# The opening of a decoder layer on eight cores: order of head projections, context transposes, weight transfers and exponentials

## Chip, cores and metric

The kernel runs on the 8 cores of one Trainium2 chip. Each core runs the same program on its own data and no core waits for another. The time is device microseconds of the slowest core.

## The reference

Three post-norm sublayers over x (4 x 256 tokens, width 128), in float32. Each core computes 128 of the 1024 output tokens.

```
x = layernorm(x + self_attention(x))      # 8 heads of 128, rotary q and k, causal mask, wq wk wv wo
x = layernorm(x + cross_attention(x, c))  # 16 heads of 64, context c of 512 tokens, layernorm of x and c,
                                          # rotary keys, scores clipped to +-11 before the softmax
x = layernorm(x + block(x))               # 16 heads of 8, causal; then 8 experts (512 wide, gelu), top 2
```

In the self-attention:

```
q, k, v = x wq, x wk, x wv;  q, k = rope(q), rope(k)
s = q k' / 128 - 1e30 [i < j];  p = softmax(s);  o = p v;  out = sum over heads of o wo
```

## The kernel before

The program is written by engine, each engine's instructions in the order of its block, with semaphores between engines. Nothing reorders them: an instruction that waits holds all that stands behind it on its engine.

**Self-attention, in a loop over steps k.** Head u passes through these places:

- `head_rows(u)` (L483, TensorE): projects q and k of the head, four instructions of the profile, into the PSUM bank `ROWS_BANK[u]` = (1, 0, 6, 1, 0, 1, 0, 1). It waits for its weights (`in_aw`) and, where an earlier head used the bank, for that head's rotation (`a_rot`). Heads 0 and 1 have a weight transfer each; heads 2 and 3 share the transfer `in_aw[2]`, which `aw_part(1)` issues.
- Rotation (L993, L998, VectorE): three products with cosines and sines from PSUM into `rot`; then a sum (L1219, GpSimd) counts `a_sum`.
- `head_scores(u)` (L463, L464, TensorE): q k' into bank 3 or 4, after `a_sum`.
- Mask and negative maximum (L982, VectorE), needing the constants; exponentials (L834, ScalarE) with row sums; reciprocal (L1007) and scaling to `prob` (L1012, VectorE).
- Transposes of the probabilities (L505, TensorE) with the identity out of the constants, copied by ScalarE (L842), then values and output in one product (L515), summed over heads in one bank.

VectorE's step k holds, in order: mask and maximum of head k-2, rotation of head k, reciprocal and scaling of head k-2. After the last head, `total` gets the residual (L1022), and the layer norm follows.

**Woven in is the preparation of the cross-attention.** The context is normalised (L819, ScalarE), transposed by TensorE with the identity (L496, into bank `CB` = 2), and copied by ScalarE to `cT` (L823, needs `vec`) and its rounded high part `cT_hi` (L826). `high_xw(c)` (L793) makes high parts of the key and value weights, GpSimd the low parts `cT_lo` (L1223) and `xw_lo` (L1228); `kv_tile` (L110 to L112) multiplies high and low parts in three products. `value_output_weights(g)` (L451) multiplies wv with wo for four heads, copied by ScalarE (L811).

**Queues.** SyncE issues the transfers one after another: xT, weights of head 0, of head 1, `const` (identity, mask), `vec`, weights of heads 2 and 3, then value-output weights and the rest. ScalarE's queue brings the context, the cosines and the sines. `keep_clock` (L117) issues matmuls on zeros whose result no one reads; `IDLE_ROPE` is 2.

The order on TensorE ahead of the loop is written out by hand, and within the loop the table `ROWS` says at which step k the projection of which head goes.

Of the kernel before, what the change touches and what calls it, by code (L numbers as in the profile page):

```python
# [27 lines left out]
ACT = mybir.ActivationFunctionType  # L28
# [3 lines left out]
P = 128  # L32
D = 128
B, S = 4, 256
NT = S // P
SC = 512
CT = SC // P
AH = 8
# [43 lines left out]
def packed(a, name, lo=0, hi=None):  # L82

    hi = PACK_W[name] if hi is None else hi
    return a["pack"][:, PACK_AT[name] + lo:PACK_AT[name] + hi]
# [7 lines left out]
def build(nc, ctx, a, out):  # L93
# [9 lines left out]
    PS = ctx.enter_context(nc.psum_tensor("PS", [P, 8, 512], F32))  # L103

    def bank(i):
        return PS[:, i, :]
# [7 lines left out]
    def keep_clock(pe, n, o):  # L114

        for _ in range(n):
            pe.matmul(o, idle[:, 0:P], idle[:], start=True, stop=True)  # L117
# [4 lines left out]
    ident = const[:, C_ID:C_ID + P]  # L122
# [196 lines left out]


    ROWS_BANK = (1, 0, 6, 1, 0, 1, 0, 1)
    ROWS = {1: 3, 4: 5, 5: 6, 6: 7}

    JOINED = 2

# [36 lines left out]
    with nc.Block() as block:  # L362

        @block.sync
        def _(sp):
            sp.dma_start(xT[:], packed(a, "xT")).then_inc(in_xT, 16)

            def aw_head(u):
                cs = slice(u * 256, u * 256 + 256)
                sp.dma_start(aw[:, cs], packed(a, f"a_w{u}")).then_inc(in_aw[u], 16)  # L370

            def aw_part(c):
                sp.dma_start(aw[:, c * 512:(c + 1) * 512], packed(a, f"a_w{c + 1}")).then_inc(in_aw[c + 1], 16)

            def xw_part(c):
                cs = slice(c * 512, c * 512 + 512)
                sp.dma_start(xw[:, cs], packed(a, "x_w", cs.start, cs.stop)).then_inc(in_xw[c], 16)

            def wvo_part(g):
                sp.dma_start(arena_a[:, 2048 + 1024 * g:3072 + 1024 * g], packed(a, f"a_wvo{g}")).then_inc(in_wvo[g], 16)  # L380

            aw_head(0)
            aw_head(1)
            sp.dma_start(const[:], packed(a, "const")).then_inc(in_const, 16)
            sp.dma_start(vec[:], packed(a, "vec")).then_inc(in_vec, 16)
            aw_part(1)
            wvo_part(0)
            xw_part(0)
            aw_part(2)
            xw_part(1)  # L390
            aw_part(3)
            wvo_part(1)
            sp.dma_start(x_cos[:], packed(a, "x_cos")).then_inc(in_cs, 16)
            sp.dma_start(x_sin[:], packed(a, "x_sin")).then_inc(in_cs, 16)
            xw_part(2)
            xw_part(3)
            sp.dma_start(xwq[:], packed(a, "x_w", 2048, 3072)).then_inc(in_late, 16)
            sp.dma_start(x_tok[:].rearrange("p t d -> p (t d)"), packed(a, "x_tok")).then_inc(in_xtok, 16)
            sp.dma_start(rows[:].rearrange("p t d -> p (t d)"), packed(a, "rows")).then_inc(in_late, 16)
            sp.dma_start(x_wo[:].rearrange("p u d -> p (u d)"), packed(a, "x_wo")).then_inc(in_late, 16)  # L400
            sp.dma_start(f_wqk[:], packed(a, "f_wqk")).then_inc(in_late, 16)
            sp.dma_start(f_wv[:], packed(a, "f_wv")).then_inc(in_late, 16)
            sp.dma_start(f_wo[:], packed(a, "f_wo")).then_inc(in_late, 16)
            sp.dma_start(gate_w[:], packed(a, "gate_w")).then_inc(in_late, 16)
            sp.dma_start(fc2_b[:], a["fc2_b"]).then_inc(in_late, 16)

            sp.wait_ge(a_PV, AH)
            for e in range(E):
                sp.dma_start(experts[:, e, :], a["experts"][e]).then_inc(in_ex, 16)
            sp.wait_ge(ln_o.out, 1)  # L410
            sp.dma_start(out, y_out[:, 0, :]).then_inc(out_done, 16)
            sp.wait_ge(out_done, 16)

        @block.tensor
        def _(pe):
# [30 lines left out]
            def value_output_weights(g):  # L446

                pe.wait_ge(in_wvo[g], 16)
                wait(pe, a_vsb, 2 * g)
                for j in range(4):  # L450
                    last = pe.matmul(PS[:, WV, j * P:(j + 1) * P], awvo[:, g, 0, j, :], awvo[:, g, 1, j, :],  # L451
                                     start=True, stop=True)
                last.then_inc(a_W, 1)
# [33 lines left out]
            head_rows(1)  # L487
            keep_clock(pe, IDLE_ROPE, bank(CB))
            head_rows(2)
            keep_clock(pe, IDLE_ROPE, bank(CB))  # L490
            for k in range(1, AH + 4):
                if k == 1:
                    head_scores(0)
                    pe.wait_ge(ln_c.out, CT)
                    for t in range(CT):
                        last = pe.transpose(PS[:, CB, t * P:(t + 1) * P], ctx_tok[:, t, :], ident)  # L496
                    last.then_inc(c_T, 1)
                if k in ROWS:
                    head_rows(ROWS[k])
                u = k - 3  # L500
                if 0 <= u < AH:
                    pe.wait_ge(a_prob, 2 * u + 2)
                    wait(pe, a_pT, u)
                    for j in range(3):
                        last = pe.transpose(PS[:, PT, j * P:(j + 1) * P],  # L505
                                            prob[:, u % 2, j * P:(j + 1) * P], ident)
                    last.then_inc(a_PT, 1)
                u = k - 4
                if 0 <= u < AH:
                    pe.wait_ge(a_pT, u + 1)  # L510
                    pe.wait_ge(a_rot, 3)
                    pe.wait_ge(a_vsb, 2 * (u // 4) + 2)
                    hs = slice(u * D, (u + 1) * D)
                    for j, (i, t) in enumerate(((0, 0), (0, 1), (1, 1))):
                        last = pe.matmul(PS[:, YB, i * D:(i + 1) * D], pT[:, u % 2, j * P:(j + 1) * P],  # L515
                                         v_sb[:, t, hs], start=(u == 0 and j == 0),
                                         stop=(u == AH - 1 and j > 0), skip_group_check=True)
                    last.then_inc(a_PV, 1)
                if k in (3, 6, 7):
                    head_values(k // 6, k % 6 % 3)  # L520
                if k in KV_MID:
                    kv_tile(KV_MID[k])
                u = k - 1
                if 1 <= u < AH:
                    head_scores(u)
                if k == 2:
                    value_output_weights(0)
                    head_rows(4)
                if k == 3:
                    head_values(0, 1)  # L530
                if k == 4:
                    value_output_weights(1)
                if k in KV_END:
                    kv_tile(KV_END[k])


            YB, QB, SB = 0, 1, 3
# [243 lines left out]
        def _(act):  # L781
# [8 lines left out]
            def high_xw(c):  # L790
                cs = slice(XW_CHUNKS[c], XW_CHUNKS[c] + 512)
                act.wait_ge(in_xw[XW_CHUNKS[c] // 512], 16)
                act.copy(xw_hi[:, cs], xw[:, cs]).then_inc(x_whi, 1)  # L793
# [30 lines left out]
                           scale=vec[:, V_CTX:V_CTX + 1]).then_inc(c_act, 1)  # L824
            act.wait_ge(c_act, 1)
            act.copy(cT_hi[:], cT[:]).then_inc(c_hi, 1)  # L826
            high_xw(0)
            for k in range(2, AH + 3):
                u = k - 2
                if 0 <= u < AH:  # L830
                    act.wait_ge(a_max, u + 1)
                    for i in range(2):
                        cols = slice(S * i, S + P * i)
                        act.activation(PS[:, SB + u % 2, cols], PS[:, SB + u % 2, cols], ACT.Exp,  # L834
                                       bias=nmax[:, u % 2, i:i + 1], scale=-1.0,
                                       accum_out=den[:, u % 2, i:i + 1])\
                           .then_inc(a_exp, 1)
                u = k - 3
                if 0 <= u < AH:
                    act.wait_ge(a_PT, u + 1)  # L840
                    wait(act, a_PV, u - 1)
                    act.copy(pT[:, u % 2, :], PS[:, PT, 0:3 * P]).then_inc(a_pT, 1)  # L842
                if k == 4:
                    wvo_copy(1)
                if k in (3, 6, 7):
                    value_copy(k // 6, k % 6 % 3)
                if k == 2:
                    wvo_copy(0)
                if k in KV_MID:
                    kv_out(KV_MID[k])  # L850
                if k == 3:
                    value_copy(0, 1)
                if k in KV_END:
                    kv_out(KV_END[k])
                if xw_step(k) is not None:
                    high_xw(xw_step(k))
# [533 lines left out]
```

## Time and profile before

| | us |
|---|---|
| Median of 3 runs (lowest, highest) | 137.65 (137.12, 137.66) |
| The profiled execution | 137.33 |
| Its span, slowest core (2) | 135.5 |
| Spans of the cores | 134.8 to 135.5 |

| Engine (core 2) | busy, us | share of the span |
|---|---|---|
| TensorE matmul | 123.8 | 91% |
| VectorE | 88.5 | 65% |
| GpSimd | 79.5 | 59% |
| ScalarE | 69.8 | 52% |

Shares are averages over the whole span, in which the three sublayers follow one another; the change touches the first of them. Matmuls are pipelined and their ends modelled, so of TensorE the starts are read: the start of the next group less the start of one is the queue time of that one.

### The profile page before, as it was taken

How to read it: one execution, taken by the hardware profiler on the slowest of the kernel's cores; microseconds unless marked ns; L12 is line 12 of the kernel's file. 1: busy time of each engine (PE TensorE's matmuls, PEld its weight loads, DVE VectorE, ACT ScalarE, POOL GpSimd, SP SyncE). 2: the span in 40 equal slices, each digit the busy share in tenths (PEclk: the TensorE clock that was granted, in tenths of full speed). 3: DMA queues.
4: the chain of work that ended last, by engine and by line, in shares of the span. 5: the costliest groups of instructions: out<-in, count | busy, mean ns of one | idle time of the engine just before them, and what ended most of it. 6: DMA issues, size and time to landing. Idle time of an engine off the chain costs nothing.

```text
span 135.5 us, 3087 instructions; the slowest of 8 cores (134.8 to 135.5 us)
## 1 busy us (share of the span) xinstructions
PE 123.8 (91%) x1150; PEld 89.5 (66%) x1154; DVE 88.5 (65%) x229; ACT 69.8 (52%) x173; POOL 79.5 (59%) x86
## 2 busy tenths in 40 slices
PE   6878899999999988999999999989888999999980
PEld 2347768997788667567657756645655665699970
DVE  0367899989787746427869867664289872376331
ACT  3040868674873528553552550500398976377640
POOL 3037665999999798899699699934303421020001
PEclk9999999999999999999999999999999999999997
DMA  3899999930000698950000000000000000000000
GB/s 83 169 281 278 294 284 317 286 110 0 2 2 5 227 262 249 306 194 15 0 0 5 0 5 0 0 5 0 0 2 0 5 0 0 0 7 0 0 0 19
DMA packets 5342, 11.56 MB, mean 85 GB/s; under 512 B 848, under 2 KB 2256, under 8 KB 5328
## 3 DMA queue, kind: packets, MB, share of 16 engines
q1 hardware_dynamic: 4896, 10.85, 27.3%
q10 hardware_dynamic: 432, 0.52, 1.6%
q8 instruction: 9, 0.15, 0.4%
q14 instruction: 5, 0.04, 0.1%
HBM read 11.31 MB, written 0.07 MB: 84 GB/s over the span
## 4 chain that ended last, share of the span: by engine, by line
PE 51%; DVE 15%; issue 12%; POOL 8%; DMA 6%; ACT 5%; SPq 2%; POOLq 0%; DVEq 0%; ACTq 0%
PE PS L575 7%; PE PS L618 7%; DMA arena_a<-in_pack 6%; PE PS L515 4%; DVE xrd L1039 4%; PE PS L631 3%; POOL kT L1199 3%; POOL kT L1197 3%; PE PS L483 3%; PE PS L472 3%; PE PS L463 2%; PE PS L505 2%; ACT arena_x L914 2%; DVE f_st L1076 2%; PE PS L690 2%
## 5 line engine op out<-in xcount | busy, mean ns | idle before, releaser
L884 ACT ACTIVATE arena_x<-PS 128x1024 f32<-128x1024 f32 x16 | 15.5, 1023 | 16.7 <-PE PS L575 16.7
L1035 DVE TENSOR_SCALAR arena_x<-arena_x 128x1024 f32<-128x1024 f32 x16 | 15.3, 979 | 10.6 <-ACT arena_x L884 10.6
L575 PE MATMUL PS<-qS,kT 32*128 32x256 f32 x256 | 16.1, 387 | 0.7 <-POOL kT L1199 0.3
L618 PE MATMUL PS<-arena_x,xv 128*32 128x256 f32 x256 | 15.4, 381 | 0.4 <-DVE arena_x L1035 0.4
L575 PEld LDWEIGHTS PS<-qS,kT 32*128 32x128 f32 x256 | 12.6, 184 | 4.2 <-issue 3.1
L117 PE MATMUL PS<-idle 128*128 128x512 bf16 x49 | 13.8, 413 | 1.4 <-POOL idle L1202 1.3
L1219 POOL TENSOR_TENSOR arena_a<-arena_a 128x512 f32<-128x512 f32 x8 | 10.2, 1279 | 4.1 <-DVE arena_a L998 4.1
L618 PEld LDWEIGHTS PS<-arena_x,xv 128*32 128x32 f32 x256 | 8.0, 110 | 6.6 <-DVE arena_x L1035 1.2
L952 ACT ACTIVATE k_t<-PS,arena_a 128x128 f32<-128x128 f32 x32 | 9.1, 369 | 5.2 <-PE PS L762 5.2
L1252 POOL TENSOR_TENSOR xs_b<-arena_x 128x512 f32<-128x512 f32 x6 | 9.7, 1633 | 3.5 <-DVE arena_x L1035 3.5
L1252 POOL TENSOR_TENSOR xs<-arena_x 128x512 f32<-128x512 f32 x8 | 11.3, 1432 | 0.6 <-DVE arena_x L1035 0.6
L998 DVE TENSOR_TENSOR arena_a<-PS,arena_a 64x512 f32<-64x512 f32 x16 | 11.0, 688 | 0.2
L483 PE MATMUL PS<-xT,arena_a 128*128 128x256 f32 x32 | 8.4, 386 | 1.7 <-DMA arena_a<-in_pack 1.7
L117 PEld LDWEIGHTS PS<-idle 128*128 128x128 bf16 x53 | 5.5, 106 | 6.7 <-issue 1.9
L1039 DVE RECIPROCAL xrd<-PS 128x256 f32<-128x256 f32 x4 | 7.0, 1757 | 4.3 <-PE PS L590 1.8
L762 PE MATMUL PS<-nT,arena_a 128*128 128x128 f32 x64 | 8.6, 278 | 0.0
L1283 POOL TENSOR_TENSOR frc<-fden,minus 128x4 f32<-128x4 f32 x3 | 3.0, 1011 | 9.1 <-ACT arena_x L914 9.1
L775 PE MATMUL PS<-arena_a,k_t 128*128 128x128 f32 x64 | 8.3, 275 | 0.0
L244 POOL TENSOR_TENSOR lno_r<-lno_mv,half 128x1 f32<-128x1 f32 x1 | 0.6, 550 | 12.9 <-DVE lno_mv L234 12.9
L483 PEld LDWEIGHTS PS<-xT,arena_a 128*128 128x128 f32 x32 | 5.7, 189 | 3.7 <-issue 3.0
L762 PEld LDWEIGHTS PS<-nT,arena_a 128*128 128x128 f32 x64 | 7.8, 192 | 0.4 <-ACT nT L946 0.4
L914 ACT ACTIVATE arena_x<-PS,fmx 128x256 f32<-128x256 f32 x16 | 7.5, 488 | 0.5 <-DVE fmx L1084 0.4
(174 smaller groups left out, 288.3 us busy)
## 6 DMA issues: line engine op xcount, KB each, us to landing
arena_a<-in_experts SPq DMA_DIRECT2D x8, 514.0 KB, 8.8
arena_a<-in_pack SPq DMA_DIRECT2D x2, 512.0 KB, 9.2
arena_x<-in_pack SPq DMA_DIRECT2D x4, 256.0 KB, 10.5
arena_a<-in_pack SPq DMA_DIRECT2D x3, 256.0 KB, 9.0
xwq<-in_pack SPq DMA_DIRECT2D x1, 512.0 KB, 11.6
x_wo<-in_pack SPq DMA_DIRECT2D x1, 512.0 KB, 12.5
f_wqk<-in_pack SPq DMA_DIRECT2D x1, 512.0 KB, 13.1
fc_b<-in_fc_b SPq DMA_DIRECT2D x1, 512.0 KB, 13.8
```

Of the source, the lines that this page charges most:

```text
L117: pe.matmul(o, idle[:, 0:P], idle[:], start=True, stop=True)
L483: last = pe.matmul(PS[:, ROWS_BANK[u], j * S:(j + 1) * S], aw[:, ws], xT[:], start=True, stop=True)
L575: last = pe.matmul(PS[:, SB + i, c * S:(c + 1) * S], kT[r, n, part, ks], qS[r, n % 2, part * S:(part + 1) * S], start=(part == 0), stop=(p ...
L618: last = pe.matmul(PS[32 * i:32 * i + 32, out_bank(n), part * S:(part + 1) * S], xv[:, 2 * j + c, 4 * n + i, part, :], xp[:, s % 2, i, c, ...
L762: last = pe.matmul(PS[:, HB + k % 2, f * P:(f + 1) * P], experts[:, k, W1 + f * P:W1 + (f + 1) * P], nT[:], start=True, stop=True)
L884: act.activation(xp[:, s % 2, 2 * m:2 * m + 2, :, :].rearrange("p i c n -> p (i c n)"), PS[:, SB + 2 * m:SB + 2 * m + 2, :].rearrange("p a ...
L914: act.activation(fs[:, g % 2, hh, :], PS[:, SB + hh, 0:S], ACT.Exp, bias=fmx[:, g % 2, hh:hh + 1], scale=-1.0, accum_out=fden[:, g, hh:hh ...
L998: last = dve.tensor_tensor(rot[to, u % 2, 1, :].rearrange(both, w=2), raw[fr, :].rearrange(both, w=2), a_rope[fr, 1, :].unsqueeze(1).to_br ...
L1035: dve.tensor_scalar(p, p, CLIP_LO, CLIP_HI, ALU.max, ALU.min).then_inc(x_clip, 1)
L1039: dve.reciprocal(xrd[:], PS[:, QB, 0:S]).then_inc(x_rd, 1)
L1219: pool.tensor_tensor(rot[:, k % 2, 0, :], rot[:, k % 2, 0, :], rot[:, k % 2, 1, :], ALU.add)\
L1252: pool.tensor_tensor(to, xp[:, s % 2, hs, 0, :], xp[:, s % 2, hs, 1, :], ALU.add).then_inc(x_s2, 1)
```

## The change

Head 3's projection moves from step 1 of the loop to a place right behind head 2's, ahead of the first scores, in place of two idle matmuls. The four context transposes move ahead of the first scores too, and now wait for the constants by name. `value_output_weights(0)` moves from step 2, behind head 1's scores, to step 1, ahead of them. SyncE issues the weights of heads 2 and 3 ahead of `const` and `vec`. ScalarE computes head 0's exponentials ahead of the first `high_xw` (L793) and behind the copies of the context. Nothing is computed otherwise.

```diff
--- before.py
+++ after.py
@@ -319,7 +319,7 @@
 
 
     ROWS_BANK = (1, 0, 6, 1, 0, 1, 0, 1)
-    ROWS = {1: 3, 4: 5, 5: 6, 6: 7}
+    ROWS = {4: 5, 5: 6, 6: 7}
 
     JOINED = 2
 
@@ -381,9 +381,9 @@
 
             aw_head(0)
             aw_head(1)
+            aw_part(1)
             sp.dma_start(const[:], packed(a, "const")).then_inc(in_const, 16)
             sp.dma_start(vec[:], packed(a, "vec")).then_inc(in_vec, 16)
-            aw_part(1)
             wvo_part(0)
             xw_part(0)
             aw_part(2)
@@ -487,14 +487,16 @@
             head_rows(1)
             keep_clock(pe, IDLE_ROPE, bank(CB))
             head_rows(2)
-            keep_clock(pe, IDLE_ROPE, bank(CB))
+            head_rows(3)
+            pe.wait_ge(in_const, 16)
+            pe.wait_ge(ln_c.out, CT)
+            for t in range(CT):
+                last = pe.transpose(PS[:, CB, t * P:(t + 1) * P], ctx_tok[:, t, :], ident)
+            last.then_inc(c_T, 1)
             for k in range(1, AH + 4):
                 if k == 1:
                     head_scores(0)
-                    pe.wait_ge(ln_c.out, CT)
-                    for t in range(CT):
-                        last = pe.transpose(PS[:, CB, t * P:(t + 1) * P], ctx_tok[:, t, :], ident)
-                    last.then_inc(c_T, 1)
+                    value_output_weights(0)
                 if k in ROWS:
                     head_rows(ROWS[k])
                 u = k - 3
@@ -524,7 +526,6 @@
                 if 1 <= u < AH:
                     head_scores(u)
                 if k == 2:
-                    value_output_weights(0)
                     head_rows(4)
                 if k == 3:
                     head_values(0, 1)
@@ -824,17 +825,22 @@
                            scale=vec[:, V_CTX:V_CTX + 1]).then_inc(c_act, 1)
             act.wait_ge(c_act, 1)
             act.copy(cT_hi[:], cT[:]).then_inc(c_hi, 1)
+
+            def head_exp(u):
+                act.wait_ge(a_max, u + 1)
+                for i in range(2):
+                    cols = slice(S * i, S + P * i)
+                    act.activation(PS[:, SB + u % 2, cols], PS[:, SB + u % 2, cols], ACT.Exp,
+                                   bias=nmax[:, u % 2, i:i + 1], scale=-1.0,
+                                   accum_out=den[:, u % 2, i:i + 1])\
+                       .then_inc(a_exp, 1)
+
+            head_exp(0)
             high_xw(0)
             for k in range(2, AH + 3):
                 u = k - 2
-                if 0 <= u < AH:
-                    act.wait_ge(a_max, u + 1)
-                    for i in range(2):
-                        cols = slice(S * i, S + P * i)
-                        act.activation(PS[:, SB + u % 2, cols], PS[:, SB + u % 2, cols], ACT.Exp,
-                                       bias=nmax[:, u % 2, i:i + 1], scale=-1.0,
-                                       accum_out=den[:, u % 2, i:i + 1])\
-                           .then_inc(a_exp, 1)
+                if 1 <= u < AH:
+                    head_exp(u)
                 u = k - 3
                 if 0 <= u < AH:
                     act.wait_ge(a_PT, u + 1)
```

TensorE's queue at the opening, from the idle matmuls behind head 1's projection to the projection of head 4 (PS are PSUM banks; `xT,arena_a` is a head projection, `const,ctx_tok` a context transpose). Rows with - are of before, with + of the change; a line number in the changed kernel differs a little.

```order
 L117 MATMUL PS<-idle 128x512 x2
-L483 MATMUL PS<-xT,arena_a 128x256 x2
-L117 MATMUL PS<-idle 128x512 x2
-L463 MATMUL PS<-arena_a 128x256
-L464 MATMUL PS<-arena_a 128x128
-L496 MATMUL PS<-const,ctx_tok 128x128 x4
-L483 MATMUL PS<-xT,arena_a 128x256 x2
+L483 MATMUL PS<-xT,arena_a 128x256 x4
+L494 MATMUL PS<-const,ctx_tok 128x128 x4
 L463 MATMUL PS<-arena_a 128x256
 L464 MATMUL PS<-arena_a 128x128
 L451 MATMUL PS<-arena_a 128x128 x4
```

The scores of head 0 (first L463) stood behind the projections of heads 0 to 2; they now stand behind those of heads 0 to 3 and the context transposes.

SyncE's queue of transfers from its second row on (`arena_a` 128x256 are the weights of heads 0 and 1, 128x512 those of heads 2 and 3).

```order
 L366 DMA xT<-in_pack 128x256
 L370 DMA arena_a<-in_pack 128x256 x2
-L384 DMA const<-in_pack 128x394
-L385 DMA vec<-in_pack 128x16
 L373 DMA arena_a<-in_pack 128x512
+L385 DMA const<-in_pack 128x394
+L386 DMA vec<-in_pack 128x16
 L380 DMA arena_a<-in_pack 128x1024
```

Constants and vectors changed places with the weights of heads 2 and 3.

ScalarE's queue from the copy of the context on, before:

```order
L823 ACTIVATE cT<-PS,vec 128x512 [waits in_vec,c_T]
L826 CAST cT_hi<-cT 128x512 [waits c_act]
L793 CAST xw_hi<-arena_x 128x512 [waits in_xw0]
L834 ACTIVATE PS,den<-PS,nmax 128x256 [waits a_max]
L834 ACTIVATE PS,den<-PS,nmax 128x128
L811 COPY wvo<-PS 128x512 [waits a_W]
```

and with the change:

```order
L824 ACTIVATE cT<-PS,vec 128x512 [waits in_vec,c_T]
L827 CAST cT_hi<-cT 128x512 [waits c_act]
L833 ACTIVATE PS,den<-PS,nmax 128x256 [waits a_max]
L833 ACTIVATE PS,den<-PS,nmax 128x128
L794 CAST xw_hi<-arena_x 128x512 [waits in_xw0]
L812 COPY wvo<-PS 128x512 [waits a_W]
```

The exponentials of head 0 and the high part of the first weight chunk changed places.

## Rows read from the trace of the kernel before

**Rows 1.** The cores: span from first to last instruction, and granted TensorE clock.
```profile
core 0: 135.0 us, clock 1.000
...
core 2: 135.5 us, clock 0.994
```

**Rows 2.** Chain of waits of core 2, opening: start us, us, what.
```profile
3.06 7.51 DMA arena_a<-in_pack
...
13.36 0.79 ACT cT L823
14.17 0.62 ACT cT_hi L826
14.79 0.52 ACT xw_hi L793
15.31 0.82 ACT PS L834 x4
```

**Rows 3.** Timeline of core 2, TensorE: start, duration, engine, line, operation.
```profile
8.83 0.59 PE L117 MATMUL PS<-idle 128*128 128x512 bf16 x2
...
10.70 1.10 PE L483 MATMUL PS<-xT,arena_a 128*128 128x256 f32 x4 [1.27 <-DMA arena_a<-in_pack]
...
11.64 0.59 PE L117 MATMUL PS<-idle 128*128 128x512 bf16 x2
...
12.07 0.59 PE L463 MATMUL PS<-arena_a 128*128 128x256 f32 x2
...
12.72 0.60 PE L496 MATMUL PS<-const,ctx_tok 128*128 128x128 f32 x4
...
13.16 1.03 PE L483 MATMUL PS<-xT,arena_a 128*128 128x256 f32 x4
...
14.02 0.59 PE L463 MATMUL PS<-arena_a 128*128 128x256 f32 x2
...
17.16 0.55 PE L505 MATMUL PS<-const,arena_a 128*128 128x128 f32 x3 [0.56 <-DVE arena_a L1012]
```

**Rows 4.** Timeline of core 2, VectorE and GpSimd around head 0.
```profile
8.58 1.39 DVE L998 TENSOR_TENSOR arena_a<-PS,arena_a 64x512 f32<-64x512 f32 x2
...
10.04 1.27 POOL L1219 TENSOR_TENSOR arena_a<-arena_a 128x512 f32<-128x512 f32 x1 [2.01 <-DVE arena_a L998]
...
12.92 0.43 DVE L982 CUSTOM_DVE_ANT_0 PS<-PS,const 128x256 f32<-128x256 f32 x1 [0.83 <-PE PS L464]
...
13.59 0.69 DVE L993 TENSOR_TENSOR arena_a<-PS,arena_a 128x512 f32<-128x512 f32 x1
...
14.29 1.39 DVE L998 TENSOR_TENSOR arena_a<-PS,arena_a 64x512 f32<-64x512 f32 x2
...
16.16 0.17 DVE L1007 RECIPROCAL rden<-den 128x2 f32<-128x2 f32 x1 [0.48 <-ACT PS L834]
16.36 0.74 DVE L1012 TENSOR_SCALAR arena_a<-PS,rden 128x256 f32<-128x256 f32 x2
```

**Rows 5.** Issues on SyncE; constants' size, time to landing; a window, ending clock, DMA share, GB/s.
```profile
2.11 0.43 SPq L384 DMA_DIRECT2D const<-in_pack  x1
...
3.06 0.44 SPq L373 DMA_DIRECT2D arena_a<-in_pack  x1
...
const<-in_pack SPq DMA_DIRECT2D x1, 197.0 KB, 6.9
...
9.00:10.60 1.60, 0.42 (x2) 0.00 (x0) 1.55 (x3) 0.71 (x2) 0.56 (x1) 1.00 0.96 285
```

**Rows 6.** Timeline of core 0: mask, first transposes, end of the head loop.
```profile
12.45 0.43 DVE L982 CUSTOM_DVE_ANT_0 PS<-PS,const 128x256 f32<-128x256 f32 x1 [0.23 <-PE PS L464]
...
16.68 0.55 PE L505 MATMUL PS<-const,arena_a 128*128 128x128 f32 x3 [0.38 <-DVE arena_a L1012]
...
43.05 0.50 DVE L1022 TENSOR_TENSOR PS<-PS,x_tok 128x128 f32<-128x128 f32 x2 [0.60 <-PE PS L515]
```

**Rows 7.** Timeline of core 2: end of the head loop.
```profile
43.51 0.50 DVE L1022 TENSOR_TENSOR PS<-PS,x_tok 128x128 f32<-128x128 f32 x2 [0.59 <-PE PS L515]
```


## The prediction

> **What bounds the kernel now.** I read the cores first. Core 2 is the longest at 135.5 us, core 0 stands at 135.0, and the clock is at its higher level, 2.4 GHz, on nearly all of the span [rows 1]. The measure is the slowest core, so the sum is made on core 2, and core 0 serves as a control. Its profiled execution took 137.33 us, 1.83 over its span. The median of the three runs is 137.65, so 0.32 above it.
>
> Then the chain of waits for the opening: it leads from the landing of the weights of heads 2 and 3 into the TensorE queue, from there to ScalarE's context copies and head 0's exponentials [rows 2]. The timeline gives the engines' own rows [rows 3, 4]. VectorE is free at 12.09 (10.70 + 1.39, the second sine product of head 1), yet starts head 0's mask and maximum only at 12.92: 0.83 us idle for the scores. It finishes head 2's rotation at 15.68 (14.29 + 1.39) and takes the reciprocal only at 16.16: 0.48 idle for the exponentials. The first transposes of probabilities start at 17.16, having waited for VectorE 0.56 [rows 3].
>
> Last, what lies behind that point. On core 2 the head loop ends, seen as the residual sum L1022, at 43.51 [rows 7], 26.35 us after 17.16. On core 0 it ends at 43.05 after starting at 16.68 [rows 6]: 26.37. The two cores differ by 0.48 at the transposes, by 0.46 at the loop's end and by 0.5 in the span. So the stretch behind head 0's transposes is rigid, and **whatever moves their start moves the end by as much**. I call that start T, and the start of head 0's mask R.
>
> **The change part by part.**
>
> *The weight issue moves up.* The weights of heads 2 and 3 are issued at 3.06, and the constants at 2.11 [rows 5]. The change puts the weights in the constants' place, 0.95 earlier. They land now at 3.06 + 7.51 = 10.57 [rows 2]. Where they will land no row shows. Lower bound: where the constants land now, 2.11 + 6.9 = 9.0. Upper bound: 10.57 as before, if another thing than the queue's order held them. Between: 197 KB of constants and 8 KB of vectors, 0.2 MB, no longer go ahead. At 285 GB/s [rows 5] that is 0.72 us, so 9.85. By the issue alone it is 9.62. I take 9.62, since all that is ahead of them in SyncE's queue stays as it was.
>
> The Trainium skill, "DMA: Bandwidth & Descriptors", section on bandwidth, gives about 358 GB/s for a core when both cores of a memory domain stream. By that figure 0.2 MB are worth an estimated 0.57 us, and T would be 0.38 later than in my sum. The 285 GB/s of this trace are lower, and the measurement decides.
>
> *The constants and the vectors move back one place.* Constants and vectors together with the weights bring the same bytes by 10.57. The context transposes, which need the identity, start at 11.55 or later (below), and the context copy needs the vectors 0.64 after that. Cost nothing, covered by about 1.0 us. Without that cover each late microsecond would be one in T.
>
> *TensorE's queue ahead of the first scores.* Head 3's projection (L483), which stood behind the transposes, and the four context transposes (L496) now go before the scores, and two idle matmuls of 0.43 go away. Starts in the rows give the queue time of each [rows 3]: projection of a pair 11.64 - 10.70 = 0.94 after a wait, and 14.02 - 13.16 = 0.86 when queued; transposes 13.16 - 12.72 = 0.44; scores to the mask's start 12.92 - 12.07 = 0.85. Before: 0.94 + 0.43 + 0.85 = 2.22 from head 2's projection to R. After: 0.94 + 0.86 + 0.44 + 0.85 = 3.09. So the reordering alone costs 0.87, and the earlier landing must pay for it. Head 2 starts 0.13 after landing, at 9.75, and R = 9.75 + 3.09 = 12.84: **0.08 gained**.
>
> Other bounds of R lie lower. Head 3 uses the bank of head 0, so its projection waits for head 0's rotation, over at 8.58 + 1.39 = 9.97 [rows 4]; with 0.86 + 0.44 + 0.85 and 0.05 for the wait, R is at least 12.17. The idle matmuls ahead of head 2 start at 8.83 and hold the queue 0.43 [rows 3]; from 9.26, R is at least 12.35. The scores need head 0's sum on GpSimd, done at 10.04 + 1.27 = 11.31 [rows 4]; they would start at 11.99.
>
> *ScalarE: context copies and exponentials.* The transposes start at 11.55 now (9.75 + 0.94 + 0.86), and the copy cT follows 13.36 - 12.72 = 0.64 later, at 12.19. cT and cT_hi take 14.79 - 13.36 = 1.43, to 13.62 [rows 2]. The mask ends 0.67 after R, at 13.51, a little sooner. Exponentials (0.82) start there and end near 14.5. VectorE rotates head 2 until R + 0.67 + 2.09 = 15.60. They are in time by a microsecond: of the 0.48 idle 0.03 to 0.04 stays as the usual step, **0.44 gained**. Putting them ahead of xw_hi (0.52) adds nothing to this: in the old order they would end near 15.0, still before 15.60. What is late instead is the high part xw_hi, near 15.1; its low part on GpSimd (1.27) ends near 16.4, behind it head 2's sum near 17.7. Scores of head 2 are due 1.93 after T, at 18.6. That cover is 0.9 us.
>
> *Other moves.* Value-output weights (0.86, L451) and the scores of head 1 swap; GpSimd's sum for head 1 is done near 13.4, and all of it is over long before T. It costs nothing: what hides it is VectorE's 3.8 us from R to T, without which the swap would show with up to 0.86.
>
> *The sum.* From R to T VectorE needs, by [rows 4]: mask 13.59 - 12.92 = 0.67, rotation 15.68 - 13.59 = 2.09, step 0.04, reciprocal to scaling 0.20, scaling 0.74, release 0.06: 3.80. T = 12.84 + 3.80 = 16.64, against 17.16: **0.52 us earlier**. The profiled execution would take 137.33 - 0.52 = 136.81, the median 137.65 - 0.52 = 137.13. I forecast **137.0**, between the two. Core 0 gains less at R: there the mask waited only 0.23 [rows 6]; it keeps the 0.44 at the exponentials, and it starts 0.5 ahead of core 2.
>
> **The rivals.**
>
> *The weights land with the constants' old time.* Landing at 9.0, R reaches its bound of 12.35, T = 16.15, gain 1.01: 136.3 to 136.6. For it: the queue's order is all that separates the two. Against it: the piece is larger by a quarter (256 KB to 197), and the engines' queues are full (DMA share 0.96 in [rows 5]).
>
> *The weights don't land sooner.* Head 2 starts at 10.70 as now, the scores stand behind two more groups, R = 13.79, and T = 13.79 + 3.80 = 17.59: **slower by 0.43**, 137.8 to 138.1. The place is TensorE's queue ahead of L463, the price 0.87 less the 0.44 of the exponentials. It decides from a landing gain under 0.43 us on the slowest core. Against it speaks the constants' landing at 9.0, though landing times differ among cores: core 0's scores were held by less.
>
> *The clock falls.* Without the two idle matmuls and with work drawn forward, TensorE is done with head 4's projection near 15.0 and idles until T, some 1.6 us, where it was 0.56. The longest gap in the opening now, from 9.42 to 10.70, was 1.28 us [rows 3], and the clock stayed at 2.4 GHz. If the new gap brings it to 1.2 GHz, work from T to head 2's scores, 1.93 us of queue, takes twice that: 138.9. It decides from 1.2 us of such loss.
> The Trainium skill, "TensorE: Matmul & The Clock Gate", part 1, says that the throttled state is the default and activity releases it; that rule speaks against taking idle matmuls away. No row of this case shows a fall between working stretches.
>
> *The gain is absorbed.* Something of fixed time behind T, a landing or GpSimd, which is full for long stretches, swallows it: 137.3 to 137.7, no difference. The equal 26.35 and 26.37 of two cores speak against it.
>
> **How the numbers follow.** About 0.5%, 0.69 us, is what a measurement of this kernel can tell from no change. Forecast (gain 0.2 to 0.8 around 0.52): 0.50. Early landing: 0.25. No sooner landing: 0.10. Clock: 0.05. Absorbed: 0.10. The range leaves the clock out and goes from the early landing, 136.3, to the late one, 138.0. Faster by over 0.5%: the early landing and 0.15 of the forecast, 0.40. Slower by over 0.5%: the clock, 0.05, and 0.05 of the late landing where a core's is later still, 0.10. Within: 0.50.
>
> **What would show it.** Right: weights of heads 2 and 3 landing near 9.6; the mask of head 0 starting 12.5 to 12.9 and held by TensorE; no idle ahead of the reciprocal L1007; T near 16.6 and L1022 26.4 later. Wrong: the mask later than 13.3, a granted clock under 1.00 behind 15 us, idle time of TensorE inside the 26.4 us, or the context transposes waiting for the constants.

## The result, and the profile after

| | before | with the change |
|---|---|---|
| Median of 21 runs, us | 137.63 | 137.19 |
| Range of those compared, us | 137.12 to 137.69 | 136.98 to 137.29 |
| Mean of those compared, us | 137.47 | 137.17 |
| Profiled execution, us | 137.33 | 137.19 |
| Slowest core, its span | core 2, 135.5 | core 1, 135.4 |

The ratio of the executions is 0.9978, interval 0.9970 to 0.9986: 0.30 us faster (0.19 to 0.41). This is the difference of the means. The medians differ by more, 0.44, because the executions of before lie in two groups, nine from 137.12 to 137.47 and ten from 137.60 to 137.69, and the median falls into the upper one. Forecast was 137.0, a gain of 0.63 against the median of 137.63, or 0.52 by the sum. The direction is right and the size about half. In some executions the granted clock of one die or both falls to about 0.81 some 21 to 23 us into the span and the time grows to 152 to 154 us; the comparisons leave those out, and of `a_nodma`, `a_nodma2`, `a_nodma_idle12`, `a_nodma_idle12b` and `a_idle8`, where 30 of 31 executions were of that kind, only the opening is read, in which the clock column still stands at 1.00.

Two cores of the profiled execution with the change, span and granted clock:

```profile
core 1: 135.4 us, clock 0.993
core 2: 134.8 us, clock 1.000
```

Core 2, on which the sum was made, is 0.6 us below the slowest now. It gained more than forecast. Its timeline (start, duration, engine, line, operation):

```profile
7.10 2.17 PE L483 MATMUL PS<-xT,arena_a 128*128 128x256 f32 x8
...
8.17 0.69 DVE L999 TENSOR_TENSOR arena_a<-PS,arena_a 128x512 f32<-128x512 f32 x1 [2.67 <-PE PS L483]
...
9.54 1.97 PE L483 MATMUL PS<-xT,arena_a 128*128 128x256 f32 x8
...
12.64 0.43 DVE L988 CUSTOM_DVE_ANT_0 PS<-PS,const 128x256 f32<-128x256 f32 x1 [0.25 <-PE PS L464]
...
16.43 0.55 PE L507 MATMUL PS<-const,arena_a 128*128 128x128 f32 x3 [0.85 <-DVE arena_a L1018]
```

Head 2's projection starts at 9.54 (forecast 9.75), straight behind the two idle matmuls, the mask 3.10 later at 12.64 (12.84), and the transposes of head 0's probabilities, T, at 16.43 (16.64), 0.73 earlier than before [rows 3]. The slowest core is another one. Core 1, same view; the row that stands by itself is from the end of the head loop:

```profile
7.71 1.89 PE L483 MATMUL PS<-xT,arena_a 128*128 128x256 f32 x8
...
8.77 0.69 DVE L999 TENSOR_TENSOR arena_a<-PS,arena_a 128x512 f32<-128x512 f32 x1 [3.35 <-PE PS L483]
...
9.48 1.39 DVE L1004 TENSOR_TENSOR arena_a<-PS,arena_a 64x512 f32<-64x512 f32 x2
...
10.95 1.28 POOL L1225 TENSOR_TENSOR arena_a<-arena_a 128x512 f32<-128x512 f32 x1 [4.28 <-DVE arena_a L1004]
...
12.59 0.78 ACT L824 ACTIVATE cT<-PS,vec 128x512 f32<-128x512 f32 x1 [4.24 <-PE PS L494]
...
13.24 0.43 DVE L988 CUSTOM_DVE_ANT_0 PS<-PS,const 128x256 f32<-128x256 f32 x1 [0.25 <-PE PS L464]
...
16.03 0.17 DVE L1013 RECIPROCAL rden<-den 128x2 f32<-128x2 f32 x1
...
17.03 0.55 PE L507 MATMUL PS<-const,arena_a 128*128 128x128 f32 x3 [0.84 <-DVE arena_a L1018]
```

```profile
43.39 0.50 DVE L1028 TENSOR_TENSOR PS<-PS,x_tok 128x128 f32<-128x128 f32 x2 [0.59 <-PE PS L517]
```

From mask to T it takes 17.03 - 13.24 = 3.79, no idle time ahead of the reciprocal, where it was 4.24 [rows 3, 4]. From T to the residual sum 43.39 - 17.03 = 26.36, as before [rows 6, 7]. But head 0's rotation, whose start I call r0, begins only at 8.77. On core 2 of before it began at 7.87, and the mask stood 5.05 behind it:

```profile
7.87 0.69 DVE L993 TENSOR_TENSOR arena_a<-PS,arena_a 128x512 f32<-128x512 f32 x1 [1.09 <-PE PS L483]
```

The chain of waits of core 1 says why r0 is late there (start, length, what):

```profile
1.32 6.55 PE PS L117 x16
7.87 1.73 PE PS L483 x8
9.60 0.43 PE PS L117 x2
10.03 0.86 PE PS L483 x4
11.01 1.10 PE PS L483 x4
12.11 0.44 PE PS L494 x4
12.55 0.43 PE PS L463 x2
```

The chain does not pass through a transfer any more. It begins with the 16 idle matmuls ahead of head 0, 6.55 us of them, and then head 0 and 1. Before, it ran through the landing of the weights [rows 2]. An idle matmul takes 0.43 us at first and half of it later, and how many take 0.43 differs from core to core. With 16 of them a core that speeds up late has head 0 waiting until 7.7. The weights of head 0 had landed by 6.8 on this core: they and those of head 1 were issued from 1.16 on, in the same line (L370), and took 4.8 and 5.6 us to land. The clock column does not show the slow start: two windows of core 1 (busy times of the engines, then clock, DMA share, GB/s):

```profile
0.00:10.00 10.00, 8.68 (x27) 4.19 (x28) 2.56 (x11) 3.14 (x6) 2.33 (x17) 1.00 0.77 174
...
14.00:18.00 4.00, 2.85 (x15) 2.02 (x14) 3.91 (x12) 2.27 (x8) 4.00 (x4) 1.00 0.93 293
```

It reads 1.00 in a stretch in which matmuls run at half their later speed. It also reads 1.00 from 14.00 to 18.00, around TensorE's gap ahead of T. That the clock did not fall there is shown rather by durations: the three transposes at T take 0.55 as before, and the stretch behind T is no longer than before.

The landing of the weights of heads 2 and 3 on core 1, taken to be the least of three transfers of line L373 (from issue at 2.10; on core 3, where head 2's projection waited for them, it is the least):

```profile
DMA to landing us min/median/max: 7.2/9.2/10.3
```

They land at 9.3, against a forecast of 9.62. Read in the same way, they land at 8.8 to 9.5 on the eight cores, 9.2 on the mean, where it was 10.0 before: 0.8 earlier, of the 0.95 by which the issue moved. Two cores are below the lower bound of 9.0. Core 2, on which the sum was made, is one of them, at 8.8.

### The profile page after: what moved, and what is told of

The parts are those of the page before. It is cut to its first block, busy times and chain, and to the rows that moved or that the text cites. A ratio compares the mean times of both kernels' runs of the same rounds, so it can differ in the third digit from the quotient of the medians.

```text
span 135.4 us, 3088 instructions; the slowest of 8 cores (134.3 to 135.4 us)
## 1 busy us (share of the span) xinstructions
PE 125.4 (93%) x1152; PEld 89.8 (66%) x1152; DVE 88.5 (65%) x229; ACT 69.9 (52%) x173; POOL 79.4 (59%) x86
## 4 chain that ended last, share of the span: by engine, by line
PE 62%; DVE 13%; issue 12%; POOL 8%; ACT 3%; POOLq 0%; DVEq 0%; ACTq 0%
PE PS L576 7%; PE PS L117 7%; PE PS L619 7%; PE PS L483 5%; PE PS L517 4%; DVE xrd L1045 4%; PE PS L691 4%; PE PS L632 3%; POOL kT L1205 3%; POOL kT L1203 3%; PE PS L472 3%; PE PS L463 2%; PE PS L507 2%; ACT f_hi L911 2%; PE PS L702 2%
## 5 line engine op out<-in xcount | busy, mean ns | idle before, releaser
L117 PE MATMUL PS<-idle 128*128 128x512 bf16 x51 | 15.9, 448 | 1.3 <-POOL idle L1208 1.3
L776 PEld LDWEIGHTS PS<-arena_a,k_t 128*128 128x128 f32 x64 | 7.7, 192 | 0.0
```

What stands on the lines that cost most here:

```text
L776: last = pe.matmul(PS[:, EB[e % 3], 0:D], hT[:, e % 2, f, :], experts[:, e, W2 + f * D:W2 + (f + 1) * D], start=(f == 0), stop=(f == FT - 1))
```

## The experiments

Two theories stood against each other. **S (start):** the time is that of a core that speeds up late. There T follows r0 by a fixed amount, 8.69 before and 8.26 with the change, and only what shortens that or brings r0 forward counts. **L (landing):** it is that of a core whose weights of heads 2 and 3 land late. All ratios are against the kernel before, on the same chip; the medians are of the executions compared; r0, mask and T are read from the timelines of all eight cores. The last column is that of cores on which no landing behind r0 holds the mask.

| kernel | median, us | ratio (interval) | T - r0 |
|---|---|---|---|
| b_copy | 137.55 | 1.0002 (0.9992 to 1.0013) | 8.69 |
| b_exp | 137.29 | 0.9987 (0.9976 to 0.9999) | 8.24 |
| b_pe | 137.21 | 0.9980 (0.9968 to 0.9992) | 8.26 |
| b_T | 137.13 | 0.9974 (0.9965 to 0.9984) | 8.24 |
| b_rows3 | 137.59 | 1.0005 (0.9996 to 1.0014) | 8.69 |
| a_noexp | 137.15 | 0.9974 (0.9957 to 0.9990) | 8.26 |
| b_idle12 | 136.99 | 0.9957 (0.9940 to 0.9974) | 8.68 |
| a_idle12 | 136.47 | 0.9927 (0.9912 to 0.9943) | 8.26 |
| a_idle12c | 136.47 | 0.9925 (0.9910 to 0.9940) | 8.26 |
| b_exp_dma_idle12 | 136.55 | 0.9928 (0.9915 to 0.9942) | 8.23 |
| mix12 | 136.29 | 0.9916 (0.9903 to 0.9929) | 8.24 |

### What sets the slowest core: the kernel before, again

`b_copy`, no edit.

> The kernel before, unchanged, against itself. Both theories: ratio 1.000 within 0.1%. What it is for is the spread of the cores. Theory S (start): the slowest core of an execution is the one whose 16 opening idle matmuls run longest at the lower clock, so head 0's rotation starts latest there; the transposes of head 0's probabilities (T) follow the start of that rotation (r0) by at least 8.69 us on such a core. Theory L (landing): the slowest core is the one on which the weights of heads 2 and 3 land latest. S expects the core with the latest r0 to be the slowest of the profiled execution, L the core with the latest landing.

Core 7 was the slowest at 135.9, in the timeline:

```profile
1.32 6.58 PE L117 MATMUL PS<-idle 128*128 128x512 bf16 x16 [1.32 <-POOL idle L1202]
...
7.74 1.89 PE L483 MATMUL PS<-xT,arena_a 128*128 128x256 f32 x8
...
8.80 0.69 DVE L993 TENSOR_TENSOR arena_a<-PS,arena_a 128x512 f32<-128x512 f32 x1 [2.70 <-PE PS L483]
...
12.30 0.70 PE L463 MATMUL PS<-arena_a 128*128 128x256 f32 x2 [0.89 <-POOL arena_a L1219]
...
13.26 0.43 DVE L982 CUSTOM_DVE_ANT_0 PS<-PS,const 128x256 f32<-128x256 f32 x1 [0.23 <-PE PS L464]
...
16.49 0.17 DVE L1007 RECIPROCAL rden<-den 128x2 f32<-128x2 f32 x1 [0.48 <-ACT PS L834]
...
17.49 0.55 PE L505 MATMUL PS<-const,arena_a 128*128 128x128 f32 x3 [0.38 <-DVE arena_a L1012]
```

r0 is 8.80, the latest of the eight; T is 17.49. The scores waited for GpSimd's sum and no weights: the mask starts at r0 + 4.46. On core 1, with the latest start of head 2 (10.32), T was 16.84. So S holds for this execution. The one before the prediction, with core 2 held by its landing, was of the other kind, and its 137.33 lies below most of the others. Of the eight profiles with 16 idle matmuls and the full clock, it is the only one whose latest T is not held by the start. The other executions of before have spans only, but an estimate can be made from them. Behind T come about 118.37 us on every core. In 60 of the 77 executions of before that were measured beside these experiments, the longest span is 135.6 or more, so T is 17.2 or later. A core held by the weights has T 6.46 behind the start of head 2's projection, which would then be 10.8; the latest in any profile here is 10.70. So by this estimate most executions are of the kind of S.

### The exponentials alone

```diff
+            head_exp(0)
             high_xw(0)
             for k in range(2, AH + 3):
                 u = k - 2
-                if 0 <= u < AH:
...
+                if 1 <= u < AH:
+                    head_exp(u)
```

> Before, with head 0's exponentials ahead of the first high part and nothing else changed. The idle time of VectorE ahead of the reciprocal of head 0 (0.48 us) should shrink to the usual step of 0.04, since the exponentials start some 0.5 us earlier and end about when head 2's rotation does. Theory S: this is the whole gain of the change, ratio 0.997, T = r0 + 8.26. Theory L: only half of what the change can give where landings are late, and as much as the change or more where they are not: ratio 0.997 to 0.998 as well, but with the spread of executions kept.

Confirmed at the reciprocal: no idle time, T = r0 + 8.24. But the gain is smaller than 0.43 (0.18 by the ratio), and the stretch from T to the end of the span grew from about 118.37 to about 118.58 on all cores, which neither theory expected. Core 0, timeline:

```profile
16.91 0.55 PE L505 MATMUL PS<-const,arena_a 128*128 128x128 f32 x3
...
17.62 1.29 POOL L1224 TENSOR_TENSOR arena_a<-arena_a 128x512 f32<-128x512 f32 x1
...
18.96 0.70 PE L463 MATMUL PS<-arena_a 128*128 128x256 f32 x2
```

The sum of head 2 on GpSimd ends at 18.91, T + 2.00, and the scores that wait for it start at T + 2.05, where they were due at T + 1.93 (core 2 of before: 19.09 against 17.16). GpSimd works off the two low parts and this sum one after another, and the first of them follows the context copies, which have not moved: it starts at r0 + 6.39 here and at r0 + 6.40 on core 7 of `b_copy`. T has come 0.45 nearer to r0, and so nearer to this sum. That is most of it. The high part behind the exponentials holds the second low part by only 0.08. The 0.12 by which these scores are late have become 0.20 at the transposes of the next head (T + 5.23 against T + 5.03) and stay so; where the 0.08 between them come from is not shown. With the context transposes drawn forward the same sum ends 1.06 behind T (core 1 of the change).

### TensorE's order alone, and its two parts

`b_pe` has the change's whole TensorE order (head 3's projection, the context transposes, and the value-output weights ahead of head 1's scores), and transfers and exponentials as before. The last of the three was not tried alone. `b_T` moves only the transposes:

```diff
             head_rows(2)
-            keep_clock(pe, IDLE_ROPE, bank(CB))
+            pe.wait_ge(in_const, 16)
+            pe.wait_ge(ln_c.out, CT)
+            for t in range(CT):
+                last = pe.transpose(PS[:, CB, t * P:(t + 1) * P], ctx_tok[:, t, :], ident)
+            last.then_inc(c_T, 1)
...
-                    pe.wait_ge(ln_c.out, CT)
-                    for t in range(CT):
...
-                    last.then_inc(c_T, 1)
```

`b_rows3` moves only head 3's projection:

```diff
-    ROWS = {1: 3, 4: 5, 5: 6, 6: 7}
+    ROWS = {4: 5, 5: 6, 6: 7}
...
             head_rows(2)
-            keep_clock(pe, IDLE_ROPE, bank(CB))
+            head_rows(3)
...
+                    pe.wait_ge(in_const, 16)
                     pe.wait_ge(ln_c.out, CT)
```

> The change's order on TensorE alone: head 3's projection and the context transposes ahead of the first scores; transfers and exponentials in the order of before. From head 2's projection to the mask of head 0 3.09 us instead of 2.22. Theory S: the slowest core has a late r0 and its mask starts at r0 + 4.47 either way; the exponentials are in time, so ratio 0.997 to 0.998. Theory L: the slowest core has the weights landing near 10.5, its mask starts near 13.8 and T near 17.6, so ratio 1.000 to 1.003.

> Before, with only the four context transposes ahead of head 0's scores (in place of two idle matmuls). If the earlier context copies are what takes the exponentials off the path: no idle time ahead of the reciprocal of head 0, T = r0 + 8.26 on cores that warm late, no giveback behind T (118.37), so the whole gain of the change, ratio 0.997 to 0.998. If head 3's projection carries it: 1.000.

> Before, with only head 3's projection ahead of head 0's scores (in place of two idle matmuls), transposes behind the scores. The context copies and the exponentials stand as late behind the mask as before, 0.48 us idle ahead of the reciprocal stays, and the scores stand 0.43 further back where the weights land late. Expected ratio 1.000 to 1.002, T = r0 + 8.69 at the least. If head 3's place carries the gain: 0.998.

The order alone gives what the change gives, within the intervals (0.9980 and 0.9978). The two parts tried alone say which one does it: the transposes (0.9974), not head 3's projection (1.0005). Both took two idle matmuls away, so that is not what gains. Core 7 of `b_T`, timeline:

```profile
8.77 0.69 DVE L993 TENSOR_TENSOR arena_a<-PS,arena_a 128x512 f32<-128x512 f32 x1 [3.19 <-PE PS L483]
...
13.22 0.43 DVE L982 CUSTOM_DVE_ANT_0 PS<-PS,const 128x256 f32<-128x256 f32 x1 [0.23 <-PE PS L464]
...
14.06 0.45 ACT L834 ACTIVATE PS<-PS,nmax 128x256 f32<-128x256 f32 x1 [0.75 <-DVE nmax L982]
...
16.01 0.17 DVE L1007 RECIPROCAL rden<-den 128x2 f32<-128x2 f32 x1
...
17.01 0.55 PE L505 MATMUL PS<-const,arena_a 128*128 128x128 f32 x3
```

The exponentials start at 14.06, with the high part behind the copies as before, and there is no wait ahead of the reciprocal. Core 4 of `b_rows3`:

```profile
12.99 0.43 DVE L983 CUSTOM_DVE_ANT_0 PS<-PS,const 128x256 f32<-128x256 f32 x1 [0.24 <-PE PS L464]
...
16.22 0.17 DVE L1008 RECIPROCAL rden<-den 128x2 f32<-128x2 f32 x1 [0.47 <-ACT PS L835]
...
17.22 0.55 PE L506 MATMUL PS<-const,arena_a 128*128 128x128 f32 x3 [0.39 <-DVE arena_a L1013]
```

The 0.47 of idle time stay, T - r0 is 8.69, and nothing is gained.

### The change without the move of the exponentials

```diff
-            head_exp(0)
             high_xw(0)
+            head_exp(0)
```

> The change with the first high part ahead of head 0's exponentials again. Both theories: the context copies are done early enough that the exponentials end near r0 + 6.2 while head 2's rotation ends at r0 + 7.2, so the order of the two does not matter: same as the change, ratio 0.9975 to 0.998, no idle time ahead of the reciprocal.

The ratio is 0.9974 against 0.9978 of the change, and the intervals overlap. With the transposes ahead, the move of the exponentials is worth nothing that can be measured here.

### Fewer idle matmuls at the start

```diff
-    IDLE_START, IDLE_ROPE, IDLE_LN2, IDLE_T, IDLE_S, IDLE_LN3 = 16, 2, 10, 3, 6, 8
+    IDLE_START, IDLE_ROPE, IDLE_LN2, IDLE_T, IDLE_S, IDLE_LN3 = 12, 2, 10, 3, 6, 8
```

in before (`b_idle12`) and in the change (`a_idle12`, later once more as `a_idle12c`), and with 8 in the change (`a_idle8`).

> Before with 12 opening idle matmuls instead of 16. At the lower clock (0.427 us each) they end at 1.32 + 12 x 0.427 = 6.44, not 7.9, so no core is held by them any longer; head 0's projection starts when its weights land, 6.1 to 6.9. Theory S: on the cores that warm late the projection itself then runs at the lower clock, two times 0.86, so head 0's rotation starts near 8.4 instead of 8.8 at the latest and the slowest core gains 0.3 to 0.5 us, ratio 0.996 to 0.998. Theory L: the slowest core is held by the landing of the weights of heads 2 and 3, which is the same, ratio 1.000.

> The change with 12 opening idle matmuls. Theory S: 0.3 to 0.5 us on top of the change, 136.7 to 136.9, ratio 0.994 to 0.995; with the late start gone, the landing of the weights of heads 2 and 3 (9.0 to 10.5) becomes the limit, which the change has moved forward. Theory L: the same as the change, ratio 0.998.

> The change with 8 opening idle matmuls. They end by 1.32 + 8 x 0.427 = 4.74, some 2 us before the first weights land. If the idle work is what raises the clock, the projections of heads 0 and 1 run at the lower clock (0.43 instead of 0.22 us each) on more cores and r0 moves back to 8.3 and more: slower than with 12, 136.8 to 137.3. If the rise comes by itself, the same as with 12, 136.5.

The result is as S expected: 12 in place of 16 gain 0.43% on before, and the change with 12 is 0.7% below before, where it was 0.2% with 16. Core 3 of `a_idle12`, its slowest:

```profile
6.89 2.22 PE L483 MATMUL PS<-xT,arena_a 128*128 128x256 f32 x8 [0.28 <-DMA arena_a<-in_pack]
...
8.03 0.69 DVE L999 TENSOR_TENSOR arena_a<-PS,arena_a 128x512 f32<-128x512 f32 x1 [2.52 <-PE PS L483]
...
12.51 0.43 DVE L988 CUSTOM_DVE_ANT_0 PS<-PS,const 128x256 f32<-128x256 f32 x1 [0.25 <-PE PS L464]
...
16.29 0.55 PE L507 MATMUL PS<-const,arena_a 128*128 128x128 f32 x3 [0.85 <-DVE arena_a L1018]
```

r0 is 8.03, the latest of the eight, where it came to 8.8 with 16; the mask stands at r0 + 4.48. Head 0 waited for its weights now (the 0.28 in the first row), no longer for idle matmuls. In `a_idle12c` the slowest core, 3, is late by another landing, that of head 1's weights, and has T at r0 + 9.19:

```profile
8.49 1.10 PE L483 MATMUL PS<-xT,arena_a 128*128 128x256 f32 x4 [1.05 <-DMA arena_a<-in_pack]
```

So in both profiles of the change with 12 a landing sets the slowest core. With 8 the idle work stops too soon. Core 5 of `a_idle8`:

```profile
1.32 3.60 PE L117 MATMUL PS<-idle 128*128 128x512 bf16 x8 [1.32 <-POOL idle L1208]
5.88 3.75 PE L483 MATMUL PS<-xT,arena_a 128*128 128x256 f32 x8 [0.97 <-DMA arena_a<-in_pack]
```

The eight instructions that project heads 0 and 1 take 3.75 us where they take 1.89 on core 1 of the change; r0 is 7.97 and T 17.27 there. That is the lower clock, by its double duration. The Trainium skill, "TensorE: Matmul & The Clock Gate", part 1, says that the throttled state is the default and activity releases it; this row agrees. In that profile three of the eight cores were like this, with T of 17.0 to 17.3. With 12 the slow pace reached into head 0's projection at most: r0 stands 1.56 behind its start on core 5 of `b_exp_dma_idle12`, the most in any profile with 12, and 1.06 where all of it runs at the quick pace.

### The order of the transfers

The change with constants and vectors ahead of the weights again, with 16 idle matmuls (`a_nodma`, `a_nodma2`) and with 12 (`a_nodma_idle12`, `a_nodma_idle12b`):

```diff
-            aw_part(1)
             sp.dma_start(const[:], packed(a, "const")).then_inc(in_const, 16)
             sp.dma_start(vec[:], packed(a, "vec")).then_inc(in_vec, 16)
+            aw_part(1)
```

> The change with the transfers in the order of before and 16 idle matmuls. Theory S: the slowest core warms late, its head 3 waits for head 0's rotation and not for weights, so the order of the transfers is worth nothing: ratio 0.997 to 0.998, as the change. Theory L: the scores of head 0 stand 0.87 us further back without an earlier landing: ratio 1.000 to 1.003.

> The change with the transfers in the order of before and 16 opening idle matmuls, once more. Theory S: the slowest core warms late and its head 3 waits for head 0's rotation, not for weights, so ratio 0.997 to 0.998, as the change. Theory L: 1.000 to 1.003.

> The change with 12 opening idle matmuls and with constants and vectors ahead of the weights of heads 2 and 3 again. If the order of the transfers counts once the start is early: head 2's projection begins at 9.8 to 10.7 and the mask 3.09 later, T up to 17.5, so 0.2 to 0.6 us slower than the same kernel with the change's transfers, ratio 0.996 to 0.999. If transfers never count: same as that kernel.

> The change with 12 opening idle matmuls and the transfers in the order of before, once more. With the late start gone, head 2's projection begins near 9.8 where it begins near 9.0 with the change's transfers, and head 0's mask 3.09 later. If that is the limit then: T 16.5 to 16.9 on most cores, 0.4 to 0.7 us slower than the 12-matmul kernel with the change's transfers (136.49), so 136.9 to 137.2, ratio 0.996 to 0.998.

With 16, one execution at the full clock took 137.23. In the two profiles the latest T are 17.09 and 16.90, against 17.03 with the change's transfers. Core 0 of `a_nodma`, which speeds up late:

```profile
9.81 2.25 PE L483 MATMUL PS<-xT,arena_a 128*128 128x256 f32 x8
...
13.19 0.43 DVE L988 CUSTOM_DVE_ANT_0 PS<-PS,const 128x256 f32<-128x256 f32 x1 [0.25 <-PE PS L464]
...
16.98 0.55 PE L507 MATMUL PS<-const,arena_a 128*128 128x128 f32 x3 [0.84 <-DVE arena_a L1018]
```

Its mask is at r0 (8.72) + 4.47: on such a core the transfers' order is worth nothing. But the 17.09 belongs to core 3, which had to wait for its weights:

```profile
10.20 1.97 PE L483 MATMUL PS<-xT,arena_a 128*128 128x256 f32 x8 [0.98 <-DMA arena_a<-in_pack]
```

So with TensorE's new order and the old transfers a landing can set the slowest core even with 16. In the times it does not show: `b_pe`, which pairs the same two, measured as the change does. With 12 the order of the transfers counts on most cores. Head 2's projection started at 9.82 on the mean of 16 cores, against 9.16 on 16 cores of `a_idle12` and `a_idle12c`. T was 16.70 against 16.08, on the mean too. The latest, core 1 of `a_nodma_idle12b`:

```profile
10.05 1.96 PE L483 MATMUL PS<-xT,arena_a 128*128 128x256 f32 x8 [1.23 <-DMA arena_a<-in_pack]
```

So the change's transfers bring T forward by 0.6 us on the mean core, once the start no longer hides it. What that is worth in time is not shown, and what was expected of the ratios stays unanswered.

### What the best opening is

`b_exp_dma_idle12`: TensorE's order of before, the change's transfers and exponentials, 12 idle matmuls. `mix12`: `b_T` with the change's transfers and 12 idle matmuls, the exponentials in their old place.

> TensorE's order of before, with the other two parts of the change (transfers, exponentials) and 12 opening idle matmuls. T = r0 + 8.26 as with the change, but the context copies stay 1.2 us later, so the low parts on GpSimd delay the sum of head 2 and the scores behind T, as in the kernel with the exponentials alone (end of span 118.58 behind T instead of 118.37). 0.1 to 0.3 us slower than the change with 12 idle matmuls: 136.6 to 136.8, ratio 0.993 to 0.995.

> Transposes ahead of the scores, head 3's projection behind them as before, weights ahead of constants, exponentials behind the high part, 12 opening idle matmuls. The scores stand 0.86 us less deep in the queue than with the change, so late landings hold the mask less, and there is no giveback behind T: T = r0 + 8.26 on nearly all cores. 0.1 to 0.3 us faster than the change with 12 idle matmuls: 136.2 to 136.4.

> The change with 12 opening idle matmuls again, on the same chip as the one above: 136.5, ratio 0.993.

`b_exp_dma_idle12` missed its expectation: 0.9928 is not slower than 0.9927. Its stretch behind T is longer, 118.51 to 118.65, as expected. What makes up for it is likely that the scores stand less deep in the queue, but that is not shown: its cores also happened to start earlier (r0 7.27 on the mean, 7.59 in `a_idle12`). `mix12` has both advantages, about 118.35 behind T and T = r0 + 8.24 or 8.25 on seven of eight cores. The eighth and slowest, core 5, was held by another landing again; its sine products waited:

```profile
8.94 1.39 DVE L998 TENSOR_TENSOR arena_a<-PS,arena_a 64x512 f32<-64x512 f32 x2 [0.62 <-DMA arena_a<-in_pack]
```

`mix12` has the lowest median, 136.29, and is faster than before and than the change; that it is faster than `a_idle12c`, 136.47, is not shown, as the intervals overlap.

## Why the prediction was wrong

- **The rigid stretch behind T: right for the change.** 26.36 to 26.38 from T to the residual sum, and 118.32 to 118.38 to the end of the span, on the eight cores. It is not a law: with the exponentials alone it grew by 0.2 (`b_exp`).
- **Exponentials, 0.44: right, and the whole gain of a core that speeds up late.** 4.24 from mask to T became 3.79. That the order of exponentials and high part would not matter beside the transposes was right too (`a_noexp`).
- **TensorE's queue, 3.09: right** (3.10 on core 2). **The landing, 9.62: right in kind,** 8.8 to 9.5 measured.
- **The step that failed: "The measure is the slowest core, so the sum is made on core 2, and core 0 serves as a control."** The sum took the start of head 0 as given and the lateness of core 2, a landing, as that of every execution. Of two ways to be late, the profiled execution showed the rarer as the slowest. A core that speeds up late has its mask at r0 + 4.46 before and r0 + 4.47 after: GpSimd's sum held the scores first, and with the change head 3's projection waits for the bank until head 0's rotation ends. R's term there is -0.01, not 0.08. The prediction had this path among its lower bounds, 12.17, but with core 2's rotation, over at 9.97. On core 1 of the change it is over at 9.48 + 1.39 = 10.87, and R is 13.24: 2.37 behind it, for the 2.20 of that bound.
- **The size.** Such a core gains 8.69 - 8.26 = 0.43. The upper ends of the two kernels, 137.69 and 137.29, are 0.40 apart, which agrees. A core held by the weights had T at 2.22 + 4.24 = 6.46 behind the start of head 2's projection, and has it at 3.09 + 3.79 = 6.88: it pays 0.42 and gets the earlier landing back, 0.66 by the 12-matmul kernels, so an estimated 0.24 net. The measured 0.30 lies between the two; how the executions divide between them was not measured. `b_T`, without the deeper queue, gained 0.36, which would fit, but the intervals overlap.
- **137.0** was set 0.13 below the sum's 137.13, towards 136.81, the sum for the profiled execution, which was one of the faster of before. The sum's 137.13 is close to the measured 137.19, but by luck: its 0.52 holds an R term of 0.08 that the slowest core does not have, and it was counted from a median in the upper of the two groups.
- **Rivals.** The clock did not fall in the gap ahead of T, nor did the weights stay late, nor was the gain absorbed. The early landing came true on some cores, and the two idle matmuls ahead of head 2 then held its projection, as on core 2. That the reordering costs 0.87 for which the landing must pay is true only of cores that are held by the weights.

## What to carry to other kernels

Where eight cores run alike and the slowest counts, ask of one profile which kinds of lateness its cores show, and make the sum for each kind; the slowest of that one execution may be the rarer kind. A transfer or an order that frees one kind is worth nothing while the other sets the time, and shows once that is mended, as the transfers did here in the start of T. Idle work that keeps TensorE busy ahead of the first data should end about when they land, counted at its slow pace: here 16 pieces held head 0 back, 8 left it slow on three cores, and 12 (1.32 + 12 x 0.43 = 6.5 at the slow pace) gained 0.4 to 0.5%.

## What was not expected of the hardware

Idle matmuls of 512 columns take 0.43 us at the start and 0.22 later, with the step at another time on each core, while the granted clock column reads 1.00 all through the opening. Sixteen of them took from 5.0 to 6.6 us on the cores of two executions of the same code (`before` and `b_copy`). The Trainium skill, "TensorE: Matmul & The Clock Gate", part 1, says that the number of slow matmuls at the start varies from run to run; the traces agree, and where the slowest of eight cores counts, it is the one that speeds up last that sets the start.
